# Four variances share one reciprocal in a transformer's layer norms, and attention's side items sit at other steps

## The diff under test

In attention the band items of even heads sit at steps 1, 3, 5, 7, 9, 19, 21, 23, 25, 27, 29 instead of 1, 3, ..., 21; the value items stay at 1, 3, 5, 7. In the three norms the variances of four chunks go to 32 partitions each of one PSUM tile, by products with 32 columns of the constant matrix; one root and one reciprocal serve the four chunks; then a product with a matrix that picks one row of the chunk's 32 spreads the factor over 128 partitions in PSUM, where the multiplication reads it. Deviations of all eight chunks are kept; GpSimd writes the picking matrix. (The branch that stored the result, which no caller used, goes.)

```diff
--- before.py
+++ after.py
@@ -290,6 +290,7 @@
 VG = P // 4
 VALUE_ITEMS = [("value", w, w + WV) for w in range(0, VG, WV)]
 REL_OUT = 2 * 4 * 16
+ITEM_STEPS = [1, 3, 5, 7, 9, 19, 21, 23, 25, 27, 29]
 
 
 def attention_plan():
@@ -300,7 +301,8 @@
     for u in range(HEADS):
         todo = VALUE_ITEMS if u % 2 else BAND_ITEMS
         for s in range(STEPS):
-            item = todo[s // 2] if s % 2 and s // 2 < len(todo) else None
+            steps_of = [n for n in ITEM_STEPS if n < 8] if u % 2 else ITEM_STEPS
+            item = todo[steps_of.index(s)] if s in steps_of else None
             steps.append((u, s // KT, s % KT, item))
     return steps
 
@@ -1013,16 +1015,21 @@
 
     with ExitStack() as ctx:
         m = Names(nc, ctx, stage)
+        GQ = 4
+        NG = NCH // GQ
+        QR = P // GQ
         mean_of = m.sb("mean_of", [P, P])
+        pick = m.sb("pick", [P, GQ, P])
         eps = m.sb("eps", [P, 1])
-        dev = [m.sb(f"dev{i}", [P, EK2, CH]) for i in range(2)]
-        sq = [m.sb(f"sq{i}", [P, EK2, CH]) for i in range(2)]
-        sd = [m.sb(f"sd{i}", [P, CH]) for i in range(2)]
-        rs = [m.sb(f"rs{i}", [P, CH]) for i in range(2)]
-        mean = [m.ps(f"mean{i}", [P, CH]) for i in range(2)]
-        var = [m.ps(f"var{i}", [P, CH]) for i in range(2)]
-        ready, mean_rdy, dev_rdy, sq_rdy, var_rdy, sd_rdy, rs_rdy, x_rdy, x_out = (
-            m.sem(n) for n in ("ready", "mean", "dev", "sq", "var", "sd", "rs", "x", "out"))
+        dev = [m.sb(f"dev{i}", [P, EK2, CH]) for i in range(2 * GQ)]
+        sq = [m.sb(f"sq{i}", [P, EK2, CH]) for i in range(GQ)]
+        sd = m.sb("sd", [P, CH])
+        rs = [m.sb(f"rs{i}", [P, CH]) for i in range(NG)]
+        mean = [m.ps(f"mean{i}", [P, CH]) for i in range(3)]
+        var = [m.ps(f"var{i}", [P, CH]) for i in range(NG)]
+        spread = [m.ps(f"spread{i}", [P, CH]) for i in range(3)]
+        ready, picked, mean_rdy, dev_rdy, sq_rdy, var_rdy, sd_rdy, rs_rdy, spread_rdy, x_rdy = (
+            m.sem(n) for n in ("ready", "picked", "mean", "dev", "sq", "var", "sd", "rs", "spread", "x"))
         m.sem.start()
         with nc.Block() as block:
             def chunk(n):
@@ -1031,25 +1038,48 @@
             @block.tensor
             def _(pe):
                 def mean_of_chunk(n):
-                    if n >= 2:
-
-                        pe.wait_ge(dev_rdy, n - 1 + ONE)
+                    if n >= 3:
+
+                        pe.wait_ge(dev_rdy, n - 2 + ONE)
                     for k in range(EK2):
-                        mm = nc.tensor.matmul(mean[n % 2][:], mean_of[:], chunk(n)[:, k], start=(k == 0), stop=(k == 1))
+                        mm = nc.tensor.matmul(mean[n % 3][:], mean_of[:], chunk(n)[:, k], start=(k == 0), stop=(k == 1))
                     mm.then_inc(mean_rdy, 1)
+
+                def variances(g):
+                    pe.wait_ge(sq_rdy, (g + 1) * GQ + ONE)
+                    for k in range(EK2):
+                        for i in range(GQ):
+                            mm = nc.tensor.matmul(var[g][i * QR:(i + 1) * QR, :], mean_of[:, 0:QR], sq[i][:, k, :],
+                                                  start=(k == 0), stop=(k == 1), skip_group_check=True)
+                    mm.then_inc(var_rdy, 1)
+
+                def spread_chunk(n):
+                    pe.wait_ge(rs_rdy, n // GQ + 1 + ONE)
+                    if n >= 3:
+
+                        pe.wait_ge(x_rdy, n - 2 + ONE)
+                    nc.tensor.matmul(spread[n % 3][:], pick[:, n % GQ, :], rs[n // GQ][:], start=True,
+                                     stop=True).then_inc(spread_rdy, 1)
                 pe.wait_ge(ready, 2 + ONE)
-                mean_of_chunk(0)
-                mean_of_chunk(1)
-                for n in range(NCH):
-                    pe.wait_ge(sq_rdy, n + 1 + ONE)
-                    if n >= 2:
-
-                        pe.wait_ge(sd_rdy, n - 1 + ONE)
-                    for k in range(EK2):
-                        mm = nc.tensor.matmul(var[n % 2][:], mean_of[:], sq[n % 2][:, k, :], start=(k == 0), stop=(k == 1))
-                    mm.then_inc(var_rdy, 1)
-                    if n + 2 < NCH:
-                        mean_of_chunk(n + 2)
+                for n in range(GQ):
+                    mean_of_chunk(n)
+                variances(0)
+                for n in range(GQ, 2 * GQ):
+                    mean_of_chunk(n)
+                pe.wait_ge(picked, 1 + GQ + ONE)
+                for n in range(GQ):
+                    spread_chunk(n)
+                variances(1)
+                for n in range(GQ, 2 * GQ):
+                    spread_chunk(n)
+
+            @block.gpsimd
+            def _(pool):
+                nc.gpsimd.memset(pick[:], 0.0).then_inc(picked, 1)
+                for i in range(GQ):
+
+                    pool.wait_ge(picked, i + 1 + ONE)
+                    nc.gpsimd.memset(pick[i * QR:i * QR + 1, i, :], 1.0).then_inc(picked, 1)
 
             @block.vector
             def _(dve):
@@ -1058,52 +1088,51 @@
 
                 def deviations(n):
                     dve.wait_ge(mean_rdy, n + 1 + ONE)
-                    if n >= 2:
-
-                        dve.wait_ge(x_rdy, n - 1 + ONE)
-                        dve.wait_ge(sq_rdy, n - 1 + ONE)
-                    nc.vector.tensor_tensor(dev[n % 2][:], chunk(n), mean[n % 2][:].unsqueeze(1).to_broadcast([P, EK2, CH]),
+                    nc.vector.tensor_tensor(dev[n][:], chunk(n), mean[n % 3][:].unsqueeze(1).to_broadcast([P, EK2, CH]),
                                             ALU.subtract).then_inc(dev_rdy, 1)
-                deviations(0)
-                for n in range(NCH):
-                    if n + 1 < NCH:
-                        deviations(n + 1)
-                    dve.wait_ge(sd_rdy, n + 1 + ONE)
-                    if n >= 2:
-
-                        dve.wait_ge(x_rdy, n - 1 + ONE)
-                    nc.vector.reciprocal(rs[n % 2][:], sd[n % 2][:]).then_inc(rs_rdy, 1)
-                    dve.wait_ge(rs_rdy, n + 1 + ONE)
-                    nc.vector.tensor_tensor(chunk(n), dev[n % 2][:], rs[n % 2][:].unsqueeze(1).to_broadcast([P, EK2, CH]),
+
+                def reciprocals(g):
+                    dve.wait_ge(sd_rdy, g + 1 + ONE)
+                    nc.vector.reciprocal(rs[g][:], sd[:]).then_inc(rs_rdy, 1)
+
+                def scale(n):
+                    dve.wait_ge(spread_rdy, n + 1 + ONE)
+                    dve.wait_ge(dev_rdy, n + 1 + ONE)
+                    nc.vector.tensor_tensor(chunk(n), dev[n][:], spread[n % 3][:].unsqueeze(1).to_broadcast([P, EK2, CH]),
                                             ALU.mult).then_inc(x_rdy, 1)
+                for n in range(GQ):
+                    deviations(n)
+                reciprocals(0)
+                for n in range(GQ, 2 * GQ):
+                    deviations(n)
+                for n in range(GQ):
+                    scale(n)
+                reciprocals(1)
+                for n in range(GQ, 2 * GQ):
+                    scale(n)
 
             @block.scalar
             def _(act):
                 def squares(n):
                     act.wait_ge(dev_rdy, n + 1 + ONE)
-                    if n >= 2:
-
-                        act.wait_ge(var_rdy, n - 1 + ONE)
-                    nc.scalar.activation(sq[n % 2][:], dev[n % 2][:], ACT.Square).then_inc(sq_rdy, 1)
+                    if n >= GQ:
+
+                        act.wait_ge(var_rdy, 1 + ONE)
+                    nc.scalar.activation(sq[n % GQ][:], dev[n][:], ACT.Square).then_inc(sq_rdy, 1)
+
+                def roots(g):
+                    act.wait_ge(var_rdy, g + 1 + ONE)
+                    if g:
+
+                        act.wait_ge(rs_rdy, g + ONE)
+                    nc.scalar.activation(sd[:], var[g][:], ACT.Sqrt, bias=eps[:]).then_inc(sd_rdy, 1)
                 act.wait_ge(ready, 2 + ONE)
-                squares(0)
-                for n in range(NCH):
-                    act.wait_ge(var_rdy, n + 1 + ONE)
-                    if n >= 2:
-
-                        act.wait_ge(rs_rdy, n - 1 + ONE)
-                    nc.scalar.activation(sd[n % 2][:], var[n % 2][:], ACT.Sqrt, bias=eps[:]).then_inc(sd_rdy, 1)
-                    if n + 1 < NCH:
-                        squares(n + 1)
-
-            if out is not None:
-                @block.sync
-                def _(sp):
-                    with sp.Fori(0, NCH) as n:
-                        sp.wait_ge(x_rdy, n + 1 + ONE)
-                        sp.dma_start(out.rearrange("(k p) n -> p k n", p=P)[:, :, bass.ds(n * CH, CH)],
-                                     x[:, :, bass.ds(n * CH, CH)]).then_inc(x_out, 16)
-                    sp.wait_ge(x_out, 16 * NCH + ONE)
+                for n in range(GQ):
+                    squares(n)
+                roots(0)
+                for n in range(GQ, 2 * GQ):
+                    squares(n)
+                roots(1)
 
 
 NEXP = 8
```

## What the kernel has to compute

```python
def _layernorm(x, axis=-1, eps=1e-05):
    m = jnp.mean(x, axis=axis, keepdims=True)
    v = jnp.var(x, axis=axis, keepdims=True)
    return (x - m) / jnp.sqrt(v + eps)
...
    # L0 attention, 16 heads of 16, relative positions clipped to +-20
    rk2 = rel_k[idx]
    rv2 = rel_v[idx]
    attn1 = jnp.einsum('bhqd,bhkd->bhqk', q, k)
    attn2 = jnp.einsum('bhqd,qkd->bhqk', q, rk2)
    attn = jax.nn.softmax((attn1 + attn2) / scale, axis=-1)
    w1 = jnp.einsum('bhqk,bhkd->bhqd', attn, v)
    w2 = jnp.einsum('bhqk,qkd->bhqd', attn, rv2)
    x = (w1 + w2).transpose(0, 2, 1, 3).reshape(B, S, E)
...
    x = _layernorm(x + L0_attn(x))
    x = _layernorm(x + L0_ffn(x))
    x = _layernorm(x + L1_attn(x))
    x = _layernorm(x + L1_ffn(x))
```

## Where the time went without the edit

| what | value |
|---|---|
| time, median of 3 runs | 4175.95 us (4172.15 to 4180.11) |
| the profiled execution: its time, its span | 4175.81 us, 4173.8 us |
| busy: PE / DVE / ACT / POOL | 3523.6 / 2729.2 / 2081.0 / 826.1 us |
| layer norm 1, first memset to the end of the last multiplication | 2300.65 to 2355.53 us, 54.9 us |
| layer norm 2 | 2769.65 to 2823.16 us, 53.5 us |
| layer norm 3 | 3398.2 to 3451.2 us, 53.1 us |
| granted TensorE clock in norm 1: first 10 us, next 23 us, last 24 us | 0.66, 0.93, 0.67 of full speed |

### Its profile

How to read it: one execution, slowest core, us unless ns; L and a number is a source line. 1 busy time by engine, 2 the same in 40 slices (tenths; PEclk the granted TensorE clock), 3 DMA queues, 4 the chain that set the end, 5 groups by cost and what they waited for, 6 DMA issues and landing times. The chain is left out here.

```text
span 4173.8 us, 90504 instructions
## 1 busy us (share of the span) xinstructions
PE 3523.6 (84%) x30380; PEld 2239.3 (54%) x30380; DVE 2729.2 (65%) x5190; ACT 2081.0 (50%) x3040; POOL 826.1 (20%) x497
## 2 busy tenths in 40 slices
PE   7589999999999999999974659986978972899990
PEld 4244444444444444444441348855766642799990
DVE  6578788887878888787862634453326763457773
ACT  6266666666666666666640222222225531346661
POOL 0423222222322222232220000000000000523436
PEclk9599999999999999999996679998999995999995
DMA  6411111111111111111115020100000003236654
GB/s 215 131 56 38 27 33 40 30 37 40 37 28 33 40 29 38 40 38 28 33 44 166 0 68 23 27 0 21 0 26 1 1 0 105 97 125 226 231 197 125
DMA packets 188843, 258.29 MB, mean 62 GB/s; under 512 B 72186, under 2 KB 147930, under 8 KB 182618
## 3 DMA queue, kind: packets, MB, share of 16 engines
q1 hardware_dynamic: 170989, 174.17, 14.2%
q0 software_dynamic: 17376, 78.13, 5.3%
HBM read 196.73 MB, written 68.29 MB: 63 GB/s over the span
## 5 line engine op out<-in xcount | busy, mean ns | idle before, releaser
L842 DVE TENSOR_TENSOR att_kmax<-att_kmax,ring 128x512 f32<-128x512 f32 x1980 | 1302.0, 683 | 194.4 <-PE ring L504 181.5
L714 ACT ACTIVATE att_prob<-score 128x1024 f32<-128x1024 f32 x1024 | 1038.0, 1024 | 581.3 <-DVE score L870 361.4
L504 PE MATMUL ring<-att_q,att_k 96*128 96x512 bf16 (+3 forms) x2508 | 773.7, 360 | 47.0 <-DVE att_kmax L842 26.9
L504 PE MATMUL score<-att_q,att_k 128*128 128x512 bf16 (+3 forms) x2434 | 629.3, 353 | 45.6 <-issue 29.2
L602 PE MATMUL oacc<-att_prob,att_v 128*32 128x256 f32 (+1 forms) x8704 | 559.2, 377 | 0.0
L504 PEld LDWEIGHTS ring<-att_q,att_k 96*128 96x128 bf16 x2508 | 234.6, 98 | 470.9 <-DVE att_kmax L842 238.3
L602 PEld LDWEIGHTS oacc<-att_prob,att_v 128*32 128x32 f32 x8704 | 266.8, 109 | 273.3 <-issue 172.4
L767 POOL PARTITION_ALL_REDUCE att_allmax<-att_kmax x66 | 214.2, 3245 | 987.8 <-DVE att_kmax L842 981.9
L1985 POOL DMA_INDIRECT slots<-moe_xtok,places x64 | 64.1, 1002 | 1426.3 <-ACT moe_xtok L2172 1407.1
L504 PEld LDWEIGHTS score<-att_q,att_k 128*128 128x128 bf16 x2434 | 218.3, 101 | 212.2 <-ACT att_prob L714 47.5
L824 DVE TENSOR_TENSOR ring<-ring,att_band 128x147 f32<-128x147 f32 (+2 forms) x726 | 206.7, 285 | 150.0 <-PE ring L504 119.9
(11 more groups left out here) (268 smaller groups left out, 6457.7 us busy)
## 6 DMA issues: line engine op xcount, KB each, us to landing
att_qband<-q_parts SPq DMA_DIRECT2D x216, 64.0 KB, 2.2
att_q<-q_parts SPq DMA_DIRECT2D x216, 64.0 KB, 2.2
att_k<-k_late SPq DMA_DIRECT2D x216, 64.0 KB, 2.2
att_k<-k_early SPq DMA_DIRECT2D x216, 64.0 KB, 2.2
slots<-in_blank SPq DMA_DIRECT2D x1, 9984.0 KB, 33.8
moe_xg<-slots SPq DMA_DIRECT2D x39, 256.0 KB, 2.9
results<-moe_y SPq DMA_DIRECT2D x39, 256.0 KB, 2.2
ffn_wb<-router_rows SPq DMA_DIRECT2D x64, 128.0 KB, 3.3
```

The source lines that it names most:

```text
L504: mm = nc.tensor.matmul(out[:, c - a:d - a], k[early][u][0:rows, kt * P:(kt + 1) * P], q[u][0:rows, c:d], start=True, stop=True)
L714: nc.scalar.activation(prob[f % NPROB][:], score[f % 2][:], ACT.Exp, scale=0.25).then_inc(exp_done, 1)
L842: nc.vector.tensor_tensor(here, here, acc[:], ALU.max).then_inc(again_read, 1)
```

## Expected

The prediction took VectorE to bound the norms and the window steps, and TensorE to pay in full for side items in windowless attention steps. It summed 4176 - 43 (norms) - 24 (attention) to about 4108 us, between 4078 and 4138 us.

## Measured

Change in run time: -1.6%.

The kernel after takes 4111.22 us (median; 4102.88 to 4114.01) against 4175.36 us before; 64 us faster by the medians, whose quotient is 0.9846. The recorded ratio is 0.9841, 95% interval 0.9829 to 0.9853. The profiled execution of after took 4110.64 us, its span is 4108.9 us.

What follows compares the result with a forecast made beforehand.

Steps and rivals of the forecast that it cites:

- The reciprocals were on the path: In each layer norm, bound by VectorE, six of eight reciprocals go: 6 x 3.35 = 20.1 us of VectorE.
- Not all of it would come back: Per norm, work before the first reciprocal and spreads before scaling leave about 39.5 us instead of 54; 43 less for three.
- Attention's 24 us: In 16 even heads four items leave windowless pairs (-1.0 us each), four join window pairs (+0.5 to +0.6): 24 us.
- The way to a slower end: Norms and window steps: TensorE at 3.4 us a mean, norm 57 us, 1.4 us an item; about 4210 us; slower 0.02.

## Afterwards

### Why the prediction was right

**The main cause.** Forecast were 4108 us, between 4078 and 4138; measured were 4111.22 us, 64 us less than before. The layer norms are 44.5 us shorter, because VectorE runs 2 reciprocals of 3.35 us in each instead of 8. Attention is 22 us shorter, because four side items in each of 16 heads moved to steps in which VectorE, which adds a window of position scores there, and not TensorE sets the pace (window steps). With the new norms alone the kernel took 4130.91 us and with the new steps alone 4156.44 us, beside 4178.87 us for the kernel before on that chip; the ratios, 0.9890 and 0.9948 (each uncertain by about 0.0016), multiply to 0.9839, where the whole change measured 0.9841. The 30 us to either side of the forecast are ten times the error of 3 us, so the steps below say more than the total.

**The reciprocals were on the path: right.** A chunk of the old norm had 3.35 + 1.22 + 1.22 = 5.8 us of VectorE, and eight such chunks explain 46 of its 54 us. VectorE idled for only 23.5 us in the three old norms, so shorter waits alone could not have given 44.5 us. When three idle reciprocals were put ahead of each real one in the new norms, the whole kernel went back to 4179.03 us, 0.9997 of the kernel before (0.9988 to 1.0007). The norms became 68.8 us longer than in the change as made, so the new structure with eight reciprocals, in two runs of four, is itself worse than the old one, by 185.8 - 161.5 = 24.3 us over three norms; attention's gain made up for that in the total. The grouping and the spread pay because of what they let VectorE leave out.

**Not all of it would come back: right, and sized well.** The prediction put a norm at 39.5 us, 43 us less for three; the norms take 39.2, 40.4 and 37.4 us, 44.5 us less. It gave no terms for the 39.5 us, so only their sum can be judged. Of 61.6 us of VectorE's work that went, 17.1 us returned as VectorE's idle time: before the first reciprocal it now waits for the last square, a variance group and the root (5.41 us in the first norm), before the last four multiplications for the spread of the second factor (2.04 us). These waits in the first norm:

```profile
2292.82 3.35 DVE L1096 RECIPROCAL ln_rs<-ln_sd 128x512 f32<-128x512 f32 x1 [5.41 <-ACT ln_sd L1128]
...
2311.04 1.22 DVE L1101 TENSOR_TENSOR x<-ln_dev,ln_spread 128x1024 f32<-128x1024 f32 x1 [2.04 <-PE ln_spread L1061]
```

**Attention's 24 us: right in mechanism, and in size to within the scatter.** In one even head, from step 12 to its end, four vacated pairs of steps gave 1.0 us each, 4.03 us; the item at step 21, now a whole one instead of a short one, cost 0.6 us; the four items in window steps cost 1.79 us together, 0.70, 0.54, 0.42 and 0.13 us a pair in their order. That is 1.64 us in those steps, against 1.5 us a head forecast. In the second even head of every pass of the loop the whole head is 1.49 to 1.54 us shorter, as forecast; in the first even head of a pass, which follows the turn of the loop, the difference scatters from -0.10 to 1.99 us, and there some 2 us were lost. With the new norms alone, where attention's code is that of before, the first even heads scatter too, from -1.43 to 1.71 us. With the new steps alone attention gained 23.9 us, in the whole change 21.8 us: over 16 heads 1.49 and 1.36 us. With steps 11, 13 and 15 emptied too, but the items packed into steps 17 to 22 instead of the window steps, attention gained 4.5 us: the window steps' slack carries the greater part of the gain. What makes the 4.5 us is in part open.

**The way to a slower end did not come about.** The prediction named a rival of about 4210 us, in which TensorE needs 3.4 us a mean throughout the norms and a window step pays a whole item and a wait. In the first norm the four means of the first group took 8.83 us and those of the second 7.31 us, where the pace of the first two means before (6.77 us, at a granted clock of 0.54) would have made 13.5 us; and the dearest window pair paid 0.70 us, not 1.4 us. The norms' granted clock was 0.84 to 0.91, above the 0.78 to 0.87 of before.

**What the sum left out.** Forecast were 43 + 24 = 67 us. The two terms as measured make 66.3 us, the spans differ by 64.9 us. The stretch from the third norm to the end is 2.7 us longer (722.6 us before, 725.3 us after), in code that the change does not touch. In the traces of the four other kernels, with the same code there, it took 723.3 to 724.2 us, so it differs by 2.7 us from trace to trace, and no run shows that the change has a part in it.

### What to carry to other kernels

When one row per token is repeated over all partitions, a slow VectorE operation works out the same numbers on every partition: put several chunks' rows side by side on the partitions, do it once, and spread the result by a product, if TensorE has the time. Count what the batch delays as well: here 28% of the saved VectorE work came back as waits of VectorE. Side work that only one engine pays for belongs in the steps that another engine bounds; price it there by the difference of two pairs of steps, with and without such work.

### What the runs showed of the hardware

Four products onto 32 partitions each ran side by side. The variance group of four chunks, 16 records of 128x512 with 32 columns, took 1.92 us at its second turn in each norm, where the variance of a single chunk before, 4 records with 128 columns, took 1.88 us, both at a granted clock of 1.00 (2.4 GHz):

```profile
2307.50 1.88 PE L1049 MATMUL ln_var<-ln_sq,ln_mean_of 128*128 128x512 f32 x4
```

That is 4 x 1.88 / 1.92 = 3.9 times the work in the time. The Trainium skill, in "TensorE: Matmul & The Clock Gate", section "Measured speedup vs the span model", gives 2.38 times for three column tiles of this size; in this trace four column tiles come closer to their number.

TensorE's granted clock was lower where VectorE made it wait longer. With three idle reciprocals ahead of each real one in the new norms it was 0.71 to 0.74, without them 0.84 to 0.91, and these 18 reciprocals made the norms 68.8 us longer for 58.7 us of added work. A wait's length alone doesn't settle the level. In the three norms of the kernel after, the first variance group came behind the same wait of 2.40 us; it took 3.50 and 3.58 us in the first two, at a granted clock of 0.53 and 0.52 (mostly the lower level, 1.2 GHz), and 1.92 us in the third, at 1.00 (2.4 GHz).
